# Out-projection in steps of two units, and a new order on all four engines, in a three-part transformer kernel

## What was changed

`project_out_first` (the out-projection of six units) and `project_out_last` (of the other two) become `project_out(m)`, which handles two units each time, with the same products in the same sequence. All four engines' lists `first` and `last` and their patterns are written anew; `first` and `last` now reach further into the layers (TensorE: to `turn_probs` 10 and from `project_v` 43), and the lags in the pattern are smaller by one or two. No product is added, removed or resized; `hold_clock` still stands 6 times and `hold_clock_late` 4 times. The diff of TensorE, cut to its core; those of ScalarE, VectorE and GpSimd change lists and patterns alone:

```diff
--- before.py
+++ after.py
-            def project_out_units(f, pairs):
-
-                for m in pairs:
-                    batch, unit = divmod(2 * m, UB)
-                    columns = ffn_ps[0][:, batch * T:(batch + 1) * T]
-                    for w in range(2):
-                        o = oT[:, (f * UNITS_PER_FFN + 2 * m + w) % OT_UNITS, :]
-                        for j in range(2):
-                            c = 2 * (unit + w) + j
-                            last = nc.tensor.matmul(columns, wo[f // PAIRS % 2][:, c, :], o[:, j * T:(j + 1) * T], start=(c == 0), stop=(c == OUT_CHUNKS - 1))
-                return last
-
-            def project_out_first(f):
-
+            def project_out(m):
+
+                f, pair = divmod(m, UNITS_PER_FFN // 2)
                 l = f // PAIRS
-                pe.wait_ge(L["oT"], UNITS_PER_FFN // 2 * (f + 1) - 1)
-                pe.wait_ge(wo_in[l % 2], 16 * (l // 2 + 1))
-                if f == FFNS - 1:
-                    pe.wait_ge(O["added"], 1)
-                elif f >= 1:
-                    pe.wait_ge(Fm["z"], f)
-                else:
-                    pe.wait_ge(S1["zT"], B)
-                project_out_units(f, range(UNITS_PER_FFN // 2 - 1))
-
-            def project_out_last(f):
-                pe.wait_ge(L["oT"], UNITS_PER_FFN // 2 * (f + 1))
-                project_out_units(f, [UNITS_PER_FFN // 2 - 1]).then_inc(L["WO"], 1)
+                pe.wait_ge(L["oT"], m + 1)
+                if pair == 0:
+                    pe.wait_ge(wo_in[l % 2], 16 * (l // 2 + 1))
+                    if f == FFNS - 1:
+                        pe.wait_ge(O["added"], 1)
+                    elif f >= 1:
+                        pe.wait_ge(Fm["z"], f)
+                    else:
+                        pe.wait_ge(S1["zT"], B)
+                batch, unit = divmod(2 * pair, UB)
+                columns = ffn_ps[0][:, batch * T:(batch + 1) * T]
+                for w in range(2):
+                    o = oT[:, (2 * m + w) % OT_UNITS, :]
+                    for j in range(2):
+                        c = 2 * (unit + w) + j
+                        last = nc.tensor.matmul(columns, wo[l % 2][:, c, :], o[:, j * T:(j + 1) * T], start=(c == 0), stop=(c == OUT_CHUNKS - 1))
+                if pair == UNITS_PER_FFN // 2 - 1:
+                    last.then_inc(L["WO"], 1)
 
...
-                (turn_probs0, 2), (scores0, 7), (turn_tokens2, 0), (hold_clock, 0), (queries2, 0), (turn_probs0, 3), (scores2, 0), (attend0, 2),
-                (turn_probs0, 4), (hold_clock, 1), (attend0, 3), (hold_clock, 2), (attend0, 4), (turn_probs0, 5), (turn_tokens2, 1),
-                (turn_probs2, 0), (queries2, 1), (attend0, 5), (scores2, 1), (hold_clock, 3), (turn_probs0, 6), (attend2, 0), (turn_probs0, 7),
-                (attend0, 6), (attend0, 7), (turn_update, 0), (hold_clock, 4), (turn_tokens2, 2), (project2, 0), (turn_probs2, 1), (queries2, 2),
-                (scores2, 2), (turn_normed, 0), (hold_clock, 5), (attend2, 1), (project_qk, 0), (project_qk, 1), (turn_tokens2, 3),
...
-                (project2, 3), (scores, 2), (project_v, 0), (turn_probs, 0), (scores, 3), (turn_normed, 3), (project_v, 1),
...
+                (scores0, 3), (values0, 6), (values0, 7), (scores0, 4), (scores0, 5), (turn_probs0, 1), (attend0, 0), (attend0, 1), (scores0, 6),
+                (scores0, 7), (hold_clock, 0), (turn_probs0, 2), (turn_tokens2, 0), (hold_clock, 1), (queries2, 0), (turn_probs0, 3), (scores2, 0),
+                (hold_clock, 2), (turn_probs0, 4), (attend0, 2), (attend0, 3), (hold_clock, 3), (turn_probs0, 5), (hold_clock, 4),
+                (turn_tokens2, 1), (turn_probs2, 0), (queries2, 1), (hold_clock, 5), (turn_probs0, 6), (scores2, 1), (attend0, 4), (attend2, 0),
+                (attend0, 5), (turn_update, 0), (turn_probs0, 7), (attend0, 6), (project2, 0), (turn_tokens2, 2), (turn_probs2, 1), (queries2, 2),
+                (attend0, 7), (turn_normed, 0), (scores2, 2), (attend2, 1), (project_qk, 0), (project_qk, 1), (turn_update, 1), (project2, 1),
...
+                (project_v, 2), (project_qk, 12), (turn_qk, 9), (attend, 1), (scores, 8), (turn_probs, 4), (project_v, 3), (project_qk, 13),
+                (turn_probs, 5), (project_out, 0), (turn_probs, 6), (attend, 2), (project_out, 1), (project_v, 4), (turn_qk, 10), (turn_probs, 7),
+                (project_out, 2), (attend, 3), (scores, 9), (project_out, 3), (scores, 10), (centre, 0), (project_qk, 14), (variance, 0),
+                (turn_qk, 11), (project_qk, 15), (turn_probs, 8), (scores, 11), (turn_qk, 12), (gates, 0), (turn_probs, 9), (project_v, 5),
+                (last_chunk, 0), (attend, 4), (values, 0), (turn_qk, 13), (scores, 12), (second_product, 0), (project_v, 6), (scores, 13),
+                (turn_probs, 10),
             ]
             in_order(first)
             last = [
-                (turn_probs, 90), (turn_qk, 93), (second_product, 10), (scores, 93), (turn_probs, 91), (turn_qk, 94), (project_v, 46),
-                (turn_out, 0), (scores, 94), (turn_qk, 95), (turn_probs, 92), (scores, 95), (attend, 45), (turn_probs, 93), (project_v, 47),
-                (turn_probs, 94), (attend, 46), (turn_probs, 95), (attend, 47), (project_out_first, 11), (project_out_last, 11), (centre, 11),
-                (variance, 11), (hold_clock_late, 0), (hold_clock_late, 1), (hold_clock_late, 2), (gates, 11), (last_chunk, 11),
-                (hold_clock_late, 3), (turn_out, 1), (values, 11), (second_product, 11),
+                (project_v, 43), (project_qk, 91), (turn_probs, 85), (project_out, 41), (project_qk, 92), (turn_qk, 89), (turn_probs, 86),
+                (scores, 88), (attend, 42), (scores, 89), (project_qk, 93), (project_v, 44), (turn_probs, 87), (turn_qk, 90), (project_qk, 94),
+                (attend, 43), (scores, 90), (turn_qk, 91), (project_out, 42), (project_out, 43), (project_qk, 95), (turn_qk, 92), (project_v, 45),
+                (centre, 10), (scores, 91), (variance, 10), (turn_probs, 88), (turn_qk, 93), (scores, 92), (turn_out, 0), (turn_probs, 89),
+                (turn_qk, 94), (gates, 10), (turn_probs, 90), (attend, 44), (scores, 93), (turn_qk, 95), (turn_probs, 91), (last_chunk, 10),
+                (scores, 94), (project_v, 46), (values, 10), (turn_probs, 92), (attend, 45), (scores, 95), (second_product, 10), (turn_probs, 93),
+                (project_v, 47), (project_out, 44), (turn_probs, 94), (attend, 46), (turn_probs, 95), (project_out, 45), (attend, 47),
+                (project_out, 46), (project_out, 47), (centre, 11), (variance, 11), (turn_out, 1), (gates, 11), (hold_clock_late, 0),
+                (last_chunk, 11), (hold_clock_late, 1), (hold_clock_late, 2), (values, 11), (hold_clock_late, 3), (second_product, 11),
             ]
             in_turn([
-                (values, FFN, 0, 3), (turn_probs, UNIT, 2, 2), (turn_qk, UNIT, 5, 2), (second_product, FFN, 0, 3), (project_v, TWO_UNITS, 2, 2),
-                (scores, UNIT, 5, 2), (turn_probs, UNIT, 3, 2), (turn_qk, UNIT, 6, 2), (project_qk, UNIT, 0, 1), (project_qk, UNIT, 1, 1),
-                (scores, UNIT, 6, 2), (attend, TWO_UNITS, 1, 2), (turn_probs, UNIT, 4, 2), (turn_qk, UNIT, 7, 2), (project_qk, UNIT, 2, 1),
-                (project_v, TWO_UNITS, 3, 2), (project_qk, UNIT, 3, 1), (turn_probs, UNIT, 5, 2), (turn_qk, UNIT, 0, 1), (scores, UNIT, 7, 2),
-                (attend, TWO_UNITS, 2, 2), (project_qk, UNIT, 4, 1), (project_v, TWO_UNITS, 0, 1), (turn_probs, UNIT, 6, 2), (scores, UNIT, 0, 1),
-                (project_out_first, FFN, 0, 2), (turn_probs, UNIT, 7, 2), (turn_qk, UNIT, 1, 1), (project_qk, UNIT, 5, 1),
-                (attend, TWO_UNITS, 3, 2), (scores, UNIT, 1, 1), (turn_qk, UNIT, 2, 1), (project_out_last, FFN, 0, 2), (project_qk, UNIT, 6, 1),
-                (turn_qk, UNIT, 3, 1), (centre, FFN, 0, 2), (scores, UNIT, 2, 1), (variance, FFN, 0, 2), (turn_probs, UNIT, 0, 1),
-                (turn_qk, UNIT, 4, 1), (scores, UNIT, 3, 1), (project_v, TWO_UNITS, 1, 1), (project_qk, UNIT, 7, 1), (turn_probs, UNIT, 1, 1),
-                (gates, FFN, 0, 2), (scores, UNIT, 4, 1), (last_chunk, FFN, 0, 2), (attend, TWO_UNITS, 0, 1),
+                (second_product, FFN, 0, 2), (project_v, TWO_UNITS, 2, 1), (scores, UNIT, 5, 1), (turn_probs, UNIT, 2, 1), (turn_qk, UNIT, 6, 1),
+                (project_qk, UNIT, 0, 0), (project_qk, UNIT, 1, 0), (project_out, TWO_UNITS, 0, 1), (turn_probs, UNIT, 3, 1), (turn_qk, UNIT, 7, 1),
+                (project_qk, UNIT, 2, 0), (scores, UNIT, 6, 1), (attend, TWO_UNITS, 1, 1), (scores, UNIT, 7, 1), (turn_probs, UNIT, 4, 1),
+                (turn_qk, UNIT, 0, 0), (project_v, TWO_UNITS, 3, 1), (project_qk, UNIT, 3, 0), (turn_probs, UNIT, 5, 1), (project_qk, UNIT, 4, 0),
+                (scores, UNIT, 0, 0), (attend, TWO_UNITS, 2, 1), (turn_probs, UNIT, 6, 1), (turn_qk, UNIT, 1, 0), (project_v, TWO_UNITS, 0, 0),
```

(93 more changed lines are left out.)

128 lines of the change are left out of this document (46 added, 82 removed).

## What the kernel has to compute

```python
x = x + attn_with_relative_positions(layernorm(x))      # 8 heads
x = x + cross_attn(context, layernorm(x))               # 8 heads
z = layernorm(x)
for i in range(6):                                      # DEPTH, DIM 128, 16 heads of 64
    z = attn_layer(shift_tokens(z), Wqkv[i], q_scale[i], k_scale[i], Wo[i]) + z
    z = ffn_layer(shift_tokens(z), ln_g[i], ln_b[i], W1[i], b1[i], W2[i], b2[i]) + z
x = x + z
# attn_layer: qkv = x @ Wqkv; q, k normed, scaled and rotated; softmax over a
# band of 32 to 64 keys; out @ Wo, a product over 16 * 64 = 1024 rows
```

## Baseline

| | before |
|---|---|
| time of three runs | 562.37, 562.9, 563.7 us; median 562.9 us |
| profiled execution: span of its slowest core | 563.0 us |
| spans of its cores | 554.5 to 563.0 us |
| PE busy | 534.5 us (95%) |
| ACT busy | 453.5 us (81%) |
| DVE busy | 451.7 us (80%) |
| POOL busy | 405.1 us (72%) |
| out-projection matmuls (L1146), busy | 47.9 us, 384 records of 278 ns |

### One profiled run, no edit

The page is one execution under the profiler, slowest core; times in us unless marked ns, Lnnn a source line. Parts: engine busy times, 40 slices in busy tenths (PEclk is TensorE's granted clock), DMA queues, the critical chain, the costliest instruction groups (busy, mean ns, idle before and its releaser), DMA issues.

```text
span 563.0 us, 13463 instructions; the slowest of 8 cores (554.5 to 563.0 us)
## 1 busy us (share of the span) xinstructions
PE 534.5 (95%) x4059; PEld 422.3 (75%) x4059; DVE 451.7 (80%) x1405; ACT 453.5 (81%) x1469; POOL 405.1 (72%) x492
## 2 busy tenths in 40 slices
PE   8999888989999999999999999999999999999875
PEld 4678776677877877778777787777877878778764
DVE  2565466879989889898898988989989889898832
ACT  2555665589899898988989989899898997988943
POOL 2403465559998869989599895998959989578520
PEclk9999799789999999999999999999999999999998
DMA  8657504003013000130001310013100030000000
GB/s 228 169 106 133 136 21 50 2 1 113 21 41 112 20 2 20 39 110 24 1 20 38 96 40 0 22 23 110 38 2 21 20 114 1 2 2 1 2 10 9
DMA packets 39954, 27.05 MB, mean 48 GB/s; under 512 B 10362, under 2 KB 36428, under 8 KB 39884
## 3 DMA queue, kind: packets, MB, share of 16 engines
q1 hardware_dynamic: 38892, 24.94, 17.3%
q10 hardware_dynamic: 624, 0.72, 0.5%
q0 software_dynamic: 368, 0.54, 0.5%
HBM read 23.30 MB, written 2.88 MB: 47 GB/s over the span
## 4 chain that ended last, share of the span: by engine, by line
PE 51%; ACT 20%; DVE 3%; issue 3%; ACTq 0%; DVEq 0%
PE bank L310 7%; PE bank L1134 7%; ACT p L1300 7%; PE bank L1146 6%; PE bank L1121 6%; PE bank_pair L1111 6%; PE bank L312 5%; PE bank L311 5%; PE bank L1098 4%; ACT qkT L1295 3%; PE bank L1204 3%; ACT L1268 3%; DVE uf L1457 2%; ACT gel L1337 1%; ACT sq L1281 1%
## 5 line engine op out<-in xcount | busy, mean ns | idle before, releaser
L1300 ACT ACTIVATE p<-p,mx 128x128 f32<-128x128 f32 x384 | 149.2, 391 | 0.2
L1548 POOL TENSOR_TENSOR rot<-own_crossed 128x512 f32<-128x512 f32 x96 | 123.5, 1287 | 4.8 <-DVE own_crossed L1426 4.5
L1532 POOL TENSOR_TENSOR p<-p,ri 128x512 f32<-128x512 f32 x96 | 100.1, 1043 | 36.5 <-DVE ri L1432 36.5
L1410 DVE CUSTOM_DVE_ANT_0 p<-bank_pair,band_f,rn 128x128 f32<-128x128 f32 x384 | 111.5, 346 | 8.3 <-PE bank_pair L1111 5.1
L1426 DVE TENSOR_TENSOR own_crossed<-bank,rot_tab 128x1024 f32<-128x1024 f32 x96 | 116.3, 1212 | 1.4 <-ACT sq L1281 0.7
L1438 DVE COPY pTl<-bank 128x512 f32<-128x512 f32 x96 | 65.2, 679 | 14.0 <-PE bank L1121 13.8
L1300 ACT ACTIVATION_READ_ACCUMULATOR p<-p,mx 128x1 f32 x384 | 72.5, 189 | 0.0
L1111 PE MATMUL bank_pair<-qkT 64*128 64x128 f32 x768 | 69.2, 298 | 2.6 <-DVE mx L1410 1.0
L1111 PEld LDWEIGHTS bank_pair<-qkT 64*128 64x128 f32 x768 | 51.1, 188 | 24.9 <-issue 17.0
L1418 DVE TENSOR_REDUCE ss<-sq 128x8 f32<-128x512 f32 x96 | 63.8, 677 | 0.7 <-ACT sq L1281 0.5
L1554 POOL TENSOR_TENSOR rot<-rot,rn 128x256 f32<-128x256 f32 x96 | 59.0, 615 | 3.8 <-ACT rn L1289 0.5
(11 more groups left out here) (234 smaller groups left out, 1139.7 us busy)
## 6 DMA issues: line engine op xcount, KB each, us to landing
wqkv_raw<-in_L_ffn_Wqkv SPq DMA_DIRECT2D x36, 256.0 KB, 2.8
wo<-in_L_ffn_Wo SPq DMA_DIRECT2D x6, 512.0 KB, 5.2
pos_scratch<-pos_sb SPq DMA_DIRECT2D x32, 80.0 KB, 4.0
sc<-pos_scratch SPq DMA_DIRECT2D x8, 256.0 KB, 5.5
w_raw<-in_L_ffn_W SPq DMA_DIRECT2D x6, 341.0 KB, 3.7
w<-in_L_ffn_W SPq DMA_DIRECT2D x6, 128.0 KB
wk_raw<-in_L_attn_w_ks SPq DMA_DIRECT2D x2, 256.0 KB, 8.3
wv_raw<-in_L_attn_w_vs SPq DMA_DIRECT2D x1, 512.0 KB, 9.9
```

The source lines that it names most:

```text
L1300: last = nc.scalar.activation(p[:, n % 5, h, :], p[:, n % 5, h, :], ACT.Exp, bias=mx[:, n % 5, h:h + 1], scale=-1.0, accum_out=psums[:, n ...
L1410: last = nc.vector.tensor_tensor_reduce(p[:, n % 5, h, :], s_ps[:, h % 2, c * T:(c + 1) * T], band_f[:, :], rn[:, n // 2 % NORMS, n % 2, h ...
L1532: nc.gpsimd.tensor_tensor(p[:, n % 5, :, :], p[:, n % 5, :, :], ri[:, n % 5, :].unsqueeze(2).to_broadcast([128, G, T]), ALU.mult).then_inc ...
L1548: nc.gpsimd.tensor_tensor(halves(rot[:, n % 4, :, :]), halves(own_crossed[:, n % 4, 0, :, :]), halves(own_crossed[:, n % 4, 1, :, :])[:, : ...
```

## Measured

The kernel now needs 9.4% more time.

| | before | after |
|---|---|---|
| median | 562.63 us (562.37 to 563.7, 4 runs) | 616.91 us (613.65 to 649.25, 4 runs) |
| ratio to before | | 1.0937, interval 1.0897 to 1.0978 |
| span of the profiled slowest core | 563.0 us | 614.3 us |
| its records on ScalarE | 1469 | 1498 |
| its table loads on ScalarE | 25 | 54 |

The change made the kernel 9.4% slower, about 54 us. In the run of 649.25 us one die had a lower clock, and the ratio leaves it out; without that run the medians are 53.4 us apart.

The account below looks back on a forecast made before the run. TensorE was taken to set the pace, nearly full in the steady layers. From 562.9 us, 1.9 for the out-projection and 0.5 each for closing stretch, middle and start were subtracted: 559.5 us, 8 in 10 between 555.0 and 563.3.

Parts of the forecast that it names:

- The change adds and removes no arithmetic: Whole kernel: the change only moves work into idle time, and its worth lies at the two ends.
- TensorE's small rest: Steady layers: TensorE's idle time, about 1.3 us in 80, some 5 us from 160 to 480 us if all were won.
- the way to the other side: Start: clock-holding products issued earlier, slowest core's clock falls, 4.3 us lost, 563.8 us; chance of slower 0.14.
- TensorE sets the pace in the steady layers: Middle of the kernel: TensorE is busy 78.67 of 80 us at full clock, so an order can win little.
- Half of the last out-projection moved ahead of the last product with the values: End: of 3.84 us of records behind the last product, 1.92 us stays there; gain 1.9 us.
- A net gain of 0.5 us from the eleventh block drawn into the closing stretch: End: the rest of that feed-forward block and the moved out-projection quarters fill idle time, 0.5 us net for both.
- 0.5 us in the middle: Steady layers: the new order wins 0.5 us of the some 5 us that TensorE is idle.
- 0.5 us at the start: Start, 4.9 us idle in 40: projections and scores drawn forward win 0.5 us, unsure even of sign.

## Review

### Why the prediction was wrong

The prediction was 559.5 us, with 555.0 to 563.3, and 0.72 for faster; the time is 616.91 us. The main cause is that ScalarE's new order puts a Ln and an Exp between the two Gelu stages of a feed-forward block. Each needs a table that is not loaded, and so does the Gelu behind them: 29 loads of 1.283 us that did not exist before, 54 where there were 25. They lie on TensorE's path, since the next products of the block wait for the last Gelu through VectorE. With those norms (and, in one block, four exponentials) moved behind the last Gelu and nothing else changed, the kernel took 570.0 us; with the four exponentials moved ahead of the first Gelu in place of that, 565.29 us. That is 47 to 52 of the 54 us. With 20 such loads added to the old kernel, the time rose from 563.52 to 594.99 us. As an estimate, about 31 of the 54 us are TensorE's wait for the loads at full clock (9 turns of 39.34 us with the wait filled, where the kernel without the loads has 35.87), about 15 us are the clock that falls behind the wait, and most of the rest is the new closing order.

The steps of the prediction, one by one:

- "The change adds and removes no arithmetic", and so an order can only win part of TensorE's small rest. This is the step that failed. True of arithmetic, it was taken as true of instructions. The order of functions on ScalarE decides how many tables are loaded, and the count went from 1469 to 1498 records. The prediction has no term for ScalarE, neither in the sum nor in the way to the other side, though ScalarE's part of the full diff shows all that is needed: which stages stand between the two Gelu stages.
- TensorE sets the pace in the steady layers, busy 78.67 of 80 us. Right as a reading of the old profile, and no protection: an engine that is nearly full has no slack to absorb a wait of 3.9 us a turn. The turn went from 36.05 to 41.23 us.
- The clock, named as the strongest way to a slower kernel, priced at 4.3 us and placed in the start. It did fall, but once in every turn, behind the wait of 3.9 us. With that wait filled with products of constants the kernel took 601.03 us in place of 616.91, at a granted clock of 1.00 in the turns in place of 0.94. So it is worth about 15 us, and comes from the loads and not from where the start holds the clock: up to block 1 the changed kernel is only 0.7 us behind.
- Half of the last out-projection moved ahead of the last product with the values, a gain of 1.9 us. Right in mechanism and size for the distance behind that product: from the start of the last product with the values to the centring product it is 4.03 us in place of 5.82. What was mis-sized is the net. The prediction let only about 1 of the 1.9 us moved ahead fall into gaps and still counted the 1.9 us in full, without a term for the other 0.9 us. With the pieces alone put into the old kernel, the last product began 0.95 us later, 0.85 us were left, and the time could not be told from before (0.998, interval 0.9952 to 1.0008).
- A net gain of 0.5 us from the eleventh block drawn into the closing stretch: wrong in sign. Three versions of the changed kernel without the 29 loads were run (the two above, and the first with one reciprocal moved on VectorE too, 566.54 us). In them the stretch from block 9's first Gelu to the end takes 79.3 to 80.5 us, and 76.7 us before. Each has a wait of 2.0 to 2.9 us in block 10, for work of ScalarE that stands behind a table load. Behind the centring product they take 11.3 to 12.6 us to the last products, by core, at a clock of 0.71 to 0.85, where the old closing order takes 10.5 to 11.5 us at 0.85 or 1.00. Which part of the new closing order would have to be undone is open.
- 0.5 us in the middle: in the changed kernel it is a loss of 41.4 us over 8 turns. For the new order without the loads the sign was right, and the gain is larger: the turn is 35.87 us in place of 36.05, 1.5 us over 8 turns. Smaller pieces of the out-projection are not the reason, as they alone left the turn at 36.06 us.
- 0.5 us at the start: not seen. The first Gelu of the first block is at 161.87 us before and at 161.6 to 162.1 us in the versions without the loads; in the changed kernel block 1's stands 0.7 us later.

So the design without its misplaced norms would have been 0.4 to 1.4% slower than before in the forms tried, and not 0.6% faster.

### What to carry to other kernels

- A new order of the same work is not the same program on ScalarE: read which functions lie between two that need another table, and count the table loads, before any sum is made of busy times. A stage whose output takes 0.43 us can cost 3.85 us by where it stands.
- Where one engine is 98% busy, ask of each of its waits what the engine at the other end would have to do for it to become long. A wait of 4 us there is paid once as a wait and once more as a fallen clock.
- When a version is far off, compare the number of records of each engine first. Here the difference of 29 records pointed to the cause, and taking the 29 loads away confirmed it.

### What the runs showed of the hardware

- A table load takes 1.283 us in all 54 cases, and little more by the clock of the timeline: the copy ahead of it ends at 324.85 us and the Ln starts at 326.17, 1.32 us later. The Trainium skill, in "ScalarE: Activation LUTs", section "What ACT_TABLE_LOAD costs", gives 1283 ns for the load, and the traces agree; it adds a drain of about 1380 ns for each switch, 2.66 us in all, which these timelines don't show, and by which 29 switches would have cost 77 us, an estimate from that page's figure, where ScalarE's busy time rose by 37.3 us and the whole loss is 54.
- A Ln followed by an Exp took two loads, one each, when they stood behind a Gelu (324.87 and 326.40 us). Behind the load that the kernel writes itself the same pair took none. The Trainium skill, in "ScalarE: Activation LUTs", section "Table sets: the hidden batching unit", has the pair in one set, for one load; in this program that held only behind the load written by hand.
- Two loads in a row for the same table left one record (20 loads more in place of 29).
- Useless products in a wait can pay: 8 products a turn for 9 turns took the time from 616.91 to 601.03 us, since TensorE's clock no longer fell from 2.4 to 1.2 GHz behind the wait (granted clock over the 8 turns 1.00 in place of 0.94).
